# Cross-attention on eight cores: keys projected in units of 512, the stacked key and query tiles filled by transfers, weights split for each head pair

**Profile.** One profiled execution on the slowest core, in us unless ns is written; L12 is line 12 of the kernel. 1 busy time (PEld: TensorE's weight loads), 2 busy tenths in 40 slices (PEclk: granted clock), 3 DMA queues, 4 the chain that ended last, 5 costly groups with the idle time before them and its releaser, 6 DMA issues. The chain is left out here.

```text
span 663.9 us, 17688 instructions; the slowest of 8 cores (661.1 to 663.9 us)
## 1 busy us (share of the span) xinstructions
PE 577.0 (87%) x6906; PEld 453.1 (68%) x6906; DVE 507.2 (76%) x781; ACT 467.1 (70%) x1014; POOL 454.3 (68%) x482
## 2 busy tenths in 40 slices
PE   0537999899999999999999999999999995795787
PEld 0424777578967986797789679867977894562454
DVE  7998979996599569767965995697579654465885
ACT  0456987697688768867976887688679764364773
POOL 5145777577967886796779678867967793252595
PEclk9997999999999999999999999999999999555799
DMA  8906100560002001100100020011001001960000
GB/s 204 215 16 174 46 19 2 149 192 18 2 21 50 2 6 33 34 2 21 34 18 2 21 50 2 6 33 34 2 22 34 18 2 42 284 199 1 0 1 8
DMA packets 26962, 33.54 MB, mean 51 GB/s; under 512 B 3968, under 2 KB 21504, under 8 KB 26368
## 3 DMA queue, kind: packets, MB, share of 16 engines
q1 hardware_dynamic: 26880, 32.41, 19.1%
HBM read 23.36 MB, written 0.13 MB: 35 GB/s over the span
## 5 line engine op out<-in xcount | busy, mean ns | idle before, releaser
L347 POOL TENSOR_TENSOR PL<-PR 128x384 f16<-128x384 f32 x136 | 194.5, 1436 | 17.5 <-ACT PR L459 8.5
L617 DVE TENSOR_TENSOR PL<-PR 128x640 f16<-128x640 f32 x136 | 122.3, 904 | 91.1 <-ACT PR L459 90.9
L459 ACT ACTIVATE PR<-psS 128x1024 f32<-128x1024 f32 x136 | 139.7, 1027 | 60.9 <-PE psS L775 49.2
L609 DVE TENSOR_REDUCE maxes<-psS 128x4 f32<-128x1024 f32 x136 | 165.8, 1224 | 4.0
L323 POOL TENSOR_TENSOR KS<-Kf,KS 64x256 f16<-64x256 f32 x136 | 91.6, 674 | 63.6 <-ACT Kf L426 63.5
L338 POOL TENSOR_TENSOR VP<-Vf,VP 128x256 f16<-128x256 f32 x136 | 89.0, 655 | 37.8 <-ACT VP L450 23.9
L425 ACT ACTIVATE KS<-psK 64x256 f16<-64x256 f32 x224 | 84.8, 378 | 11.6 <-PE psK L679 10.1
L786 PE MATMUL psK<-VP,PR 128*128 128x129 f16 x1088 | 84.6, 220 | 0.2 <-ACT PR L459 0.2
L775 PE MATMUL psS<-QA,KS 128*128 128x256 f16 x544 | 81.9, 273 | 2.2 <-DVE KS L591 2.2
L775 PE MATMUL psS<-QB,KU 65*128 65x256 f16 x544 | 80.5, 272 | 0.0
L679 PE MATMUL psV<-Wqkv_hi,XT_hi 128*128 128x128 f16 x544 | 76.1, 221 | 0.0
(11 more groups left out here) (256 smaller groups left out, 1068.8 us busy)
## 6 DMA issues: line engine op xcount, KB each, us to landing
W_late<-in_experts SPq DMA_DIRECT2D x11, 768.0 KB, 12.2
KU<-KS SPq DMA_DIRECT2D x64, 128.0 KB, 2.3
W_early<-in_experts SPq DMA_DIRECT2D x6, 768.0 KB, 12.6
W_early<-in_ctx SPq DMA_DIRECT2D x4, 1024.0 KB, 12.3
W_early<-in_L_xattn_Wkv SPq DMA_DIRECT2D x2, 896.0 KB, 13.2
Wout<-in_L_xattn_Wout SPq DMA_DIRECT2D x1, 1024.0 KB, 17.9
W_early<-in_L_xattn_Wq SPq DMA_DIRECT2D x1, 896.0 KB, 6.6
KU<-KS SPq DMA_DIRECT2D x16, 32.0 KB, 1.8
```

Source lines behind the costliest of these rows:

```text
L347: nc.gpsimd.tensor_tensor(PL[:, buf, CUT:], PR[:, buf, CUT:], hi, ALU.subtract).then_inc(rest_pool, 1)
L459: nc.scalar.activation(PR[:, buf, :], psS[:, buf, :], ACT.Exp, scale=S_SCALE).then_inc(probs, 1)
L609: nc.vector.tensor_reduce(maxes[:, ds(s, 1), :], psS[:, buf, :].rearrange("p (u n) -> p u n", u=4), AX.X, ALU.max).then_inc(guess_read, 1)
L617: nc.vector.tensor_tensor(PL[:, buf, 0:CUT], PR[:, buf, 0:CUT], hi, ALU.subtract).then_inc(rest_dve, 1)
```

**Old kernel.**

| what | value |
|---|---|
| time of the runs, us | 666.78, 725.71, 757.55 |
| profiled execution, us | 666.69 |
| its span on the slowest core, us | 663.9 |
| spans of the cores, us | 661.1 to 663.9 |
| busy share TensorE / VectorE / ScalarE / GpSimd | 87% / 76% / 70% / 68% |
| granted TensorE clock, mean of a core | 0.938 to 0.956 |
| from 306.20 to 333.00 us (projection half): TensorE / VectorE / ScalarE / GpSimd busy, us | 25.36 / 25.70 / 23.49 / 17.70 |
| from 333.00 to 361.00 us (mostly attention half): the same | 27.61 / 16.99 / 19.10 / 23.82 |
| projection step at 321 us: starts of the value, key and rough-score matmuls, us | 321.06 / 321.74 / 322.50, next step 322.82 |
| early step: starts of the rough-score matmuls and of the maximum after them, us | 310.25 / 310.68 |

**Computes.**

```python
def xattn(x, latents):          # x: context (4, 4096, 256), latents (4, 256, 256)
    x, lat = layer_norm(x, g_m, b_m), layer_norm(latents, g_l, b_l)
    q = lat @ Wq                                     # 16 heads of 64
    k, v = split(concatenate([x, lat], axis=1) @ Wkv, 2)
    dots = einsum('bhid,bhjd->bhij', q, k) * 64 ** -0.5
    return einsum('bhij,bhjd->bhid', softmax(dots), v) @ Wout
x = x + xattn(ctx_1024, layernorm(x))
x = x + self_attention(layernorm(x))                 # circulant projections, 16 heads
x = x + mixture(layernorm(x))                        # 16 experts, 4 chosen, and one shared
```

**Change tried.**

- Keys are projected in units of 512: one matmul of 512 columns in place of two of 256. The rough scores of a unit fill all four banks of `psS`, and one reduction takes their maximum.
- The high and low parts of keys (`K_hi`, `K_lo`, a ring of three chunks of 1024 keys) and queries (`Q_hi`, `Q_lo`) are written with both heads on 128 rows. Transfers then copy them into the stacked tiles `KS`, `KU`, `QA`, `QB`. GpSimd computes `K_lo`, and VectorE that of the first and the last unit.
- The weights of pair p+1 are loaded and split in three pieces during the attention steps of pair p; the early experts' weights are loaded ahead of them.
- `VALUES` tells how many value steps follow each unit. The shares of VectorE and GpSimd in the low part of the probabilities (640 and 384 columns) are the same before and after.

```diff
+UNIT = 2 * SLOT
+UNITS = (NTOK + UNIT - 1) // UNIT
+CHUNK = 2
+CHUNKS = (UNITS + CHUNK - 1) // CHUNK
+K_BUFS = 3
+DVE_UNITS = (0, UNITS - 1)
+VALUES = (2, 1, 2, 1, 2, 1, 2, 3)
+EARLY_V = NS - 1
+WEIGHT_STEPS = (4, 7, 10)
 OUTPUT_STEP = 1
+def unit_width(u):
+    return min(UNIT, NTOK - u * UNIT)
...
-        W_hi = sb("Wqkv_hi", [P, DC, 3 * INNER], F16)
-        W_lo = sb("Wqkv_lo", [P, DC, 3 * INNER], F16)
+        W_raw = sb("Wqkv_raw", [P, DC, 3, P], F32)
+        W_hi = sb("Wqkv_hi", [P, 2, DC, 3, P], F16)
+        W_lo = sb("Wqkv_lo", [P, 2, DC, 3, P], F16)
...
+        K_hi = sb("K_hi", [P, K_BUFS, CHUNK * UNIT], F16)
+        K_lo = sb("K_lo", [P, K_BUFS, CHUNK * UNIT], F16)
+        Q_hi = sb("Q_hi", [P, NLAT], F16)
+        Q_lo = sb("Q_lo", [P, NLAT], F16)
         VP = sb("VP", [P, NT, 2, VW], F16)
         vflat = VP[:, :, :, :].rearrange("p t h v -> p (t h) v")
-        Kf = sb("Kf", [P, 2, SLOT], F32)
+        Kf = sb("Kf", [P, 2, UNIT], F32)
...
+        def k_psum(u):
+            w = unit_width(u)
+            if u == 0:
+                return psS[:, 1, 512:512 + w]
+            return psV[:, 0, 0:w] if u == 1 else psK[:, u % 2, 0:w]
+        def k_slot(p, u):
+            return (p * CHUNKS + u // CHUNK) % K_BUFS, slice(u % CHUNK * UNIT, u % CHUNK * UNIT + unit_width(u))
...
+        guesses = psS[:, :, :].rearrange("p a (b n) -> p (a b) n", b=2)
...
+        def pieces_through(p):
+            return 1 + 3 * p
...
+            def load_weights(p):
+                for w in range(3):
+                    sp.dma_start(W_raw[:, :, w, :], Ws[w][:, :, p * P:(p + 1) * P]).then_inc(w_in, 16)
...
             sp.wait_ge(turned, TURNS)
-            for w in range(3):
-                sp.dma_start(rest_raw[:, w, :, :], Ws[w][:, :, P:INNER]).then_inc(rest_in, 16)
+            experts.load_early(sp, ins)
             for p in range(PAIRS):
...
+                if p + 1 < PAIRS:
+                    sp.wait_ge(w_lo, pieces_through(p))
+                    load_weights(p + 1)
+                sp.wait_ge(q_lo, p + 1)
+                for h in range(2):
+                    rows = slice(64 * h, 64 * h + 64)
+                    for half in range(2):
+                        sp.dma_start(QA[64 * half:64 * half + 64, h, :], Q_hi[rows, :]).then_inc(q_copied, 16)
+                    sp.dma_start(QB[0:64, h, :], Q_lo[rows, :]).then_inc(q_copied, 16)
+                for c in range(CHUNKS):
+                    first, last = c * CHUNK, min(UNITS, (c + 1) * CHUNK) - 1
+                    keys = slice(unit_keys(first).start, unit_keys(last).stop)
+                    slot, width_ = (p * CHUNKS + c) % K_BUFS, keys.stop - keys.start
+                    for u in range(first, last + 1):
+                        if u in DVE_UNITS:
+                            sp.wait_ge(k_lo, dve_units(p, u))
+                        else:
+                            sp.wait_ge(k_lo2, pool_units(p, u))
                     for h in range(2):
...
+                        rows = slice(64 * h, 64 * h + 64)
+                        sp.dma_start(KS[0:64, h, keys], K_hi[rows, slot, 0:width_]).then_inc(k_copied[c], 16)
+                        sp.dma_start(KS[64:128, h, keys], K_lo[rows, slot, 0:width_]).then_inc(k_copied[c], 16)
+                        sp.dma_start(KU[0:64, h, keys], K_hi[rows, slot, 0:width_]).then_inc(k_copied[c], 16)
...
             def main():
                 pool.wait_ge(xt_lo, len(POOL_LO))
-                key_step(0, 0)
                 for p in range(PAIRS):
                     at = p * NS
-                    def value_step(s, buf, keys):
-                        tiles = ds(s * 4, 4)
+                    def key_step(u, values):
+                        slot, cols = k_slot(p, u)
+                        pool.wait_ge(k_raw, pool_units(p, u))
+                        pool.wait_ge(v_lo, at + values + AHEAD)
+                        if pool_units(p, u) > 1:
+                            pool.wait_ge(k_lo2, pool_units(p, u) - 1)
+                        nc.gpsimd.tensor_tensor(K_lo[:, slot, cols], Kf[:, u % 2, 0:unit_width(u)], K_hi[:, slot, cols],
+                                                ALU.subtract).then_inc(k_lo2, 1)
+                    def value_step(s, keys):
                         pool.wait_ge(v_hi, at + s + 1)
...
+                        pool.wait_ge(k_lo2, pool_units(p, keys))
+                        pool.wait_ge(v_lo, at + s + AHEAD)
+                        nc.gpsimd.tensor_tensor(vflat[:, ds(s * 4, 4), XDH + 1:VW],
+                                                Vf[:, s % 2, :].rearrange("p (t d) -> p t d", d=XDH),
+                                                vflat[:, ds(s * 4, 4), 0:XDH], ALU.subtract).then_inc(v_lo, 1)
+                    key_step(1, 0)
+                    v = 0
+                    for u in range(2, UNITS):
+                        if u not in DVE_UNITS:
+                            key_step(u, v)
+                        for s in range(v, v + VALUES[u - 2]):
+                            value_step(s, min(u, UNITS - 2))
+                        v += VALUES[u - 2]
...
+            def key_step(p, u):
+                slot, cols = k_slot(p, u)
+                act.wait_ge(k_proj, p * UNITS + u + 1)
+                before = p * CHUNKS + u // CHUNK - K_BUFS
+                if u % CHUNK == 0 and before >= 0:
+                    act.wait_ge(k_copied[before % CHUNKS], COPIED * (before // CHUNKS + 1))
+                nc.scalar.activation(K_hi[:, slot, cols], k_psum(u), ACT.Copy, scale=KV_DOWN).then_inc(k_hi, 1)
+                if u not in DVE_UNITS:
+                    if pool_units(p, u) > 2:
+                        act.wait_ge(k_lo2, pool_units(p, u) - 2)
+                    nc.scalar.activation(Kf[:, u % 2, 0:unit_width(u)], k_psum(u), ACT.Copy,
+                                         scale=KV_DOWN).then_inc(k_raw, 1)
+            def start_pair(p):
+                act.wait_ge(q_proj, p + 1)
+                if p > 0:
+                    act.wait_ge(q_copied, COPIED * p)
+                nc.scalar.activation(Q_hi[:, :], psS[:, 1, 0:NLAT], ACT.Copy, scale=KV_DOWN).then_inc(q_hi, 1)
+                key_step(p, 0)
             def output_step(m):
                 act.wait_ge(o_turned, m + 1)
                 nc.scalar.copy(OT[:, m, :], psO).then_inc(o_copied, 1)
...
                     def weight_step(i):
                         if i == 0:
...
+                            act.wait_ge(w_in, 16 * 3 * (p + 2))
+                        nc.scalar.activation(W_hi[:, (p + 1) % 2, :, i, :], W_raw[:, :, i, :], ACT.Copy,
+                                             scale=W_UP).then_inc(w_hi, 1)
+                    key_step(p, 1)
+                    v = 0
+                    for u in range(2, UNITS):
+                        key_step(p, u)
+                        for s in range(v, v + VALUES[u - 2]):
+                            value_step(s)
+                        v += VALUES[u - 2]
+                    for s in range(v, EARLY_V - 1):
+                        value_step(s)
                     act.wait_ge(row_sum, p + 1)
                     nc.scalar.copy(QB[64:65, 0, :], psK[0:1, 0, 0:NLAT]).then_inc(row_ready2, 1)
-                    value_step(EARLY_V - 1, (EARLY_V - 1) % 2)
+                    value_step(EARLY_V - 1)
                     for s in range(NS):
                         prob_step(s, s % 2)
-                        if s in LATE_V:
-                            value_step(LATE_V[s], LATE_V[s] % 2)
+                        if s == 0:
+                            value_step(EARLY_V)
                         if s == OUTPUT_STEP and p > 0:
                             output_step(p - 1)
-                        if p == 0 and 0 <= s - REST_STEP < REST_PIECES:
-                            weight_step(s - REST_STEP)
+                        if p + 1 < PAIRS and s in WEIGHT_STEPS:
+                            weight_step(WEIGHT_STEPS.index(s))
                     if p + 1 < PAIRS:
-                        start_pair(p + 1, at + NS)
+                        start_pair(p + 1)
...
+            def key_step(p, u):
+                slot, cols = k_slot(p, u)
+                dve.wait_ge(k_hi, p * UNITS + u + 1)
+                nc.vector.scalar_tensor_tensor(K_lo[:, slot, cols], k_psum(u), KV_DOWN, K_hi[:, slot, cols],
                                                ALU.mult, ALU.subtract).then_inc(k_lo, 1)
...
+            def start_pair(p):
+                dve.wait_ge(q_hi, p + 1)
+                nc.vector.scalar_tensor_tensor(Q_lo[:, :], psS[:, 1, 0:NLAT], KV_DOWN, Q_hi[:, :], ALU.mult,
+                                               ALU.subtract).then_inc(q_lo, 1)
+                key_step(p, 0)
             def main():
-                start_pair(0, 0)
+                start_pair(0)
                 for p in range(PAIRS):
                     at = p * NS
...
+                    def max_step(u):
+                        w = unit_width(u)
```

(165 more changed lines are left out.)

135 lines of the change are left out of this document (23 added, 112 removed).

**After the run.** The kernel now needs 1.2% less time.

| what | before | after |
|---|---|---|
| time, us | 666.7 (666.61 and 666.78) | 658.86 (median of 657.78 to 659.83, 4 runs) |
| ratio, 95% interval | | 0.9882 [0.9851, 0.9913] |
| span of the profiled execution, slowest core, us | 663.9 | 657.8 |
| spans of the cores, us | 661.1 to 663.9 | 651.8 to 657.8 |
| busy TensorE / VectorE / ScalarE / GpSimd, us | 577.0 / 507.2 / 467.1 / 454.3 | 559.9 / 449.6 / 386.9 / 411.2 |

What follows compares the result with a forecast made beforehand. ScalarE limited the projection steps; with larger units, TensorE and the loop through the maximum would bind. From 666.8 us, 21.6 for the units and 3 for the weights gave 642 us, range 628 to 660.

Steps and rivals of the forecast that it cites:

- ScalarE was the limit of the projection steps: In projection steps of 256 keys, ScalarE's copies set 1.76 us a step; TensorE needs about 1.55 us.
- larger units would lift it: A unit of 512 keys costs ScalarE 2.3 to 2.7 us where two steps took 3.51; TensorE and a loop bind instead.
- a unit takes 3.0 to 3.2 us: Projection of 512 keys: 3.0 us by the loop through the maximum, 3.2 by TensorE's sum with two value steps.
- the loop with the maximum: One unit's rough scores hold all four banks, so the next wait for the maximum; 3.0 us with matmuls and handover.
- the transfers would cost nothing on the path unless they disturbed the attention steps: Transfers got no term in the 642 us sum; they appear only in the slower case.
- one rival in which they disturb the attention steps: Extra copies, weight pieces and transfers add 0.25 us in each of 136 attention steps, 34 us, giving 679; slower: 0.08.
- the diff leaves the attention half as it is: In each pair, 17 attention steps of 1.58 us each stay as they are.
- the small weight pieces fit ScalarE's idle time: Three small weight pieces per pair fit ScalarE's idle 0.55 us per attention step.
- pair 0 would gain 3 us: Twelve wide weight pieces leave pair 0 for three small ones per pair: some 3 us more gained.
- the units' share: Larger projection units start the last maximum 2.7 us earlier in each pair, 21.6 us over eight pairs.

**Why the prediction was wrong in size.**

The forecast was 642 us, 24.6 us faster; the kernel took 658.86, 7.8 us faster than 666.7 (ratio 0.9882 [0.9851, 0.9913]). The direction held and the time lay within the range of 628 to 660, but the gain was a third of the forecast. The main cause is a stall in pair 0, 11.87 us on the slowest core, that the order of SyncE's transfers made, and the second is 0.8 us given back in each pair by one wait of GpSimd. With both taken away the kernel took 643.43 us, 22.6 us faster than the kernel before on that chip (666.0). A third and smaller loss is that the projection steps of the kernel before were shorter than the forecast had them.

- **That ScalarE was the limit of the projection steps, and that larger units would lift it: half right.** ScalarE's key copies did come 1.76 us apart without idle time, and afterwards it waits 62.3 us for TensorE ahead of them, where it waited 10.1. But the forecast left VectorE out: for thirteen steps its maximum (1.23 us) and its split of keys (0.42) filled the step without idle time as well, 1.71 us each, and the row maximum hangs on that chain. Two steps were thus 3.41 us and not the 3.51 that the forecast took from one pair of ScalarE's copies. (The four kinds of copies that it names add up to 1.91 us, more than the step, since their records overlap.)
- **That a unit takes 3.0 to 3.2 us: right on the average, at the upper end.** Seven units take 22.18 us, 3.17 each. TensorE's rough-score matmuls of neighbouring units start alternately 3.09 and 3.28 us apart (309.85, 312.94, 316.22, 319.30 us): the loop with the maximum binds the one, TensorE's own work with two value steps the other. The loop had been put at 3.0 from terms of 2.25 and 0.64, which make 2.9; it measured 2.29 and 0.79. A pair gains 0.24 us a unit and not some 0.4, and 1.98 us in this half, not 2.7.
- **That the transfers would cost nothing on the path unless they disturbed the attention steps: this is the step that failed most.** The forecast had one rival in which they disturb the attention steps, gave them no term in the sum, and left out SyncE's program. The changed kernel loads the early experts' weights ahead of the key transfers of pair 0; six issues of 768 KB take SyncE 12.77 us, and with the small loads behind them the first key transfer leaves at 77.24 us. The ring for the high part of the keys has three chunks, so ScalarE waits for it 11.87 us on the slowest core and 6.3 on the fastest. With those loads moved behind the key transfers the kernel took 649.92 us: 8.9 us of the missing 16.8 (8.2 by the ratios).
- **That the diff leaves the attention half as it is: wrong.** The forecast took the attention half as unchanged. Among other new waits, one of GpSimd for its own subtraction was added ahead of its last value step. The step then starts 0.04 us behind VectorE's subtraction, takes 1.30 us and not 0.65, and the fourth exponential of each pair waits 1.66 us for GpSimd and not 0.90. Taking the wait away as well as moving the loads gave 643.43 us, another 6.5 us; putting it alone into the kernel before gave 672.08 us, 6.1 us more than that kernel's 666.0. The rule of the Trainium skill, "SBUF — State Buffer", section "SBUF: two separate sides", is that a VectorE instruction with two SBUF inputs, as here, and a GpSimd instruction take a shared port pair as an exclusive lock, and that the one that starts first has it for its whole instruction. The traces agree in kind, with 0.65 against 1.30 us for the same instruction 0.07 us ahead of VectorE or 0.04 us behind it; in size the 1.30 is a little short of the 1.44 that the remaining 0.79 us of VectorE's subtraction and 0.65 us would make.
- **That the small weight pieces fit ScalarE's idle time: right.** In a pair of the changed kernel the exponentials around a piece start at 342.83 and 344.41 us, 1.58 apart as elsewhere.
- **That pair 0 would gain 3 us beside the units' share: about right.** With both losses gone, its sums come at 117.3 us and not at 124.5, 7.2 us earlier, where 5.7 had been forecast. Which part the weight pieces have in that was not tried. That excess offsets part of what each later pair falls short by (1.96 us against 2.7, which is 5.2 us in seven). That the forecast of 642 us is close to the 643.43 of the kernel without the two losses is thus in part luck.

**What to carry to other kernels.**

When a change moves transfers, read SyncE's program as one more engine in order: sum the issue times of what stands ahead of each transfer that somebody waits for, and ask how many chunks of a ring lie between the two. A bulk load that nobody needs soon belongs behind the small transfers of the running stage. The length of a step is safer read over many steps, and from each engine that has no idle time in them, than from one pair of starts on one engine. And where VectorE and GpSimd work side by side, a difference of 0.1 us in who starts first can cost 0.8 us, so a wait on an engine's own earlier instruction is worth leaving out where nothing needs it.

**What the runs showed of the hardware that was not expected.**

- **Some 0.6 of GpSimd's 1.4 us went with VectorE's work.** The low-part subtraction of 384 columns had been taken for an instruction of 1.44 us that nearly fills the step of 1.58. Its shortest instance takes 0.825 us, the median 1.41 us, and the one at 345.56 us starts 0.10 us behind VectorE's 0.82 us and takes 1.41, while one that starts 0.04 us ahead of VectorE's takes 0.83:

```profile
L401 POOL TENSOR_TENSOR PL<-PR x136: 825/1410/1505, 97.9 to 542.2; 128x384 f16<-128x384 f32 x136
```

```profile
345.46 0.82 DVE L675 TENSOR_TENSOR PL<-PR 128x640 f16<-128x640 f32 x1 [0.74 <-ACT PR L511]
345.56 1.41 POOL L401 TENSOR_TENSOR PL<-PR 128x384 f16<-128x384 f32 x1 [0.15 <-ACT PR L511]
...
347.14 0.83 POOL L401 TENSOR_TENSOR PL<-PR 128x384 f16<-128x384 f32 x1 [0.17 <-ACT PR L511]
347.18 2.27 DVE L675 TENSOR_TENSOR PL<-PR 128x640 f16<-128x640 f32 x2
```

- **Issuing a transfer was slower behind large ones.** Three weight loads of 128 KB took SyncE 4.36 us behind the experts' loads (2.1 us on the core where they took least) and 1.36 us without them. The section "Issuing engines are not separate DMA queues" of the Trainium skill's "DMA: Bandwidth & Descriptors" calls the issue time usually small relative to the transfer itself; one by one that holds here (0.60 us of issue against 2.4 to landing for a key transfer), while the queue of them was what ScalarE waited for. Whether the slower issue comes from the transfer engines or from memory was not tried.
- **The longest stalls went with a lower clock, but not always.** From 70 to 83 us TensorE was busy for 5.29 of 13 us in the changed kernel, and the granted clock of 45 to 97 us on that core, the slowest, was 0.81 to 0.82 of full speed, a mean between the two levels of 1.2 and 2.4 GHz; with the loads moved it was busy 11.70 us there and the clock was 1.00 from 70 us on. Among the cores of the changed kernel, the two with the longest waits (10.5 and 11.9 us) had a clock of 0.78 and 0.81 from 83 to 97 us, and the two with the shortest (7.0 and 6.3) had 1.00; all had 1.00 from 97 us on. With only GpSimd's wait taken out, cores 2 and 3 stayed at 0.81 up to 187 us, one with a stall of 10.1 us and one with none of that kind, while core 0 was at 1.00 from 97 us on after 10.2 us. So the stall does not explain that longer spell, and that it causes the shorter one was not isolated.
